# Score products from three bf16 parts in one stack, and from two fp32r parts in stacks on two row halves

**Trace summary.** The page is one execution under the profiler, slowest core; times in us unless marked ns, Lnnn a source line. Parts: engine busy times, 40 slices in busy tenths (PEclk is TensorE's granted clock), DMA queues, the critical chain, the costliest instruction groups (busy, mean ns, idle before and its releaser), DMA issues.

```text
span 107.6 us, 1931 instructions; the slowest of 8 cores (106.1 to 107.6 us)
## 1 busy us (share of the span) xinstructions
PE 94.9 (88%) x667; PEld 72.4 (67%) x667; DVE 77.8 (72%) x184; ACT 51.9 (48%) x108; POOL 46.4 (43%) x69
## 2 busy tenths in 40 slices
PE   4968499999999799998999999999999999999900
PEld 1315498898878454553656659978888978898700
DVE  2474869689999969965495991838993386827991
ACT  4955484994124867977766629381031302031200
POOL 5878715449700030002399900072658728440220
PEclk9999859999999999999999999999999999999995
DMA  0897488997770830000000000000000000000022
GB/s 12 173 247 245 126 174 249 261 187 229 212 208 29 289 112 3 0 5 0 11 0 0 3 6 0 0 0 0 0 0 0 0 9 0 0 0 0 0 97 97
DMA packets 7188, 8.03 MB, mean 75 GB/s; under 512 B 1554, under 2 KB 5413, under 8 KB 7179
## 3 DMA queue, kind: packets, MB, share of 16 engines
q1 hardware_dynamic: 6800, 7.45, 25.5%
q0 software_dynamic: 352, 0.45, 1.4%
q10 hardware_dynamic: 27, 0.01, 0.0%
HBM read 4.11 MB, written 0.52 MB: 43 GB/s over the span
## 4 chain that ended last, share of the span: by engine, by line
PE 48%; DVE 23%; issue 9%; DMA 7%; POOL 6%; SPq 2%; ACT 1%; POOLq 1%; DVEq 0%
DVE row_max L1016 12%; DMA xt<-in_xt 7%; PE o_bank L516 6%; PE s_bank L399 5%; PE o_bank L399 4%; POOL qk_room L1399 4%; PE m_bank L483 4%; PE x_bank L390 3%; PE m_bank L567 3%; PE o_bank L390 3%; PE s_bank L503 3%; DVE qf L1075 2%; PE o_bank L539 2%; PE x_bank L539 2%; PE s_bank L610 2%
## 5 line engine op out<-in xcount | busy, mean ns | idle before, releaser
L1016 DVE TENSOR_REDUCE row_max<-m_bank 128x2 f32<-128x512 f32 x32 | 20.1, 683 | 2.3 <-PE m_bank L483 2.2
L798 ACT ACTIVATE probs<-s_bank 128x512 f32<-128x512 f32 x25 | 14.4, 596 | 6.3 <-PE s_bank L503 6.1
L483 PE MATMUL m_bank<-k_stack,q_stack 97*128 97x256 bf16 x64 | 12.4, 276 | 1.0 <-DVE row_max L1016 0.5
L503 PE MATMUL s_bank<-q_stack,k_stack 100*128 100x256 bf16 x50 | 9.0, 274 | 0.4 <-DMA q_stack<-top_t 0.2
L1399 POOL TENSOR_TENSOR qk_room<-qk_room 128x448 f32<-128x448 f32 (+2 forms) x6 | 5.4, 904 | 7.4 <-DVE qk_room L1118 7.2
L516 PE MATMUL o_bank<-probs,v_ones 128*32 128x256 f32 x128 | 8.6, 385 | 0.0
L428 PE MATMUL o_bank<-warm 128*128 128x512 bf16 x17 | 6.2, 533 | 2.4 <-DVE warm L1182 1.4
L1390 POOL TENSOR_TENSOR state_in<-far_in,mod_n 128x512 f32<-128x512 f32 (+1 forms) x4 | 4.1, 1056 | 9.0 <-DVE mod_n L1089 9.0
L483 PEld LDWEIGHTS m_bank<-k_stack,q_stack 97*128 97x128 bf16 x64 | 4.5, 99 | 4.0 <-DVE row_max L1016 3.0
L1399 POOL TENSOR_TENSOR qk_room<-qk_room,v_self 128x384 f32<-128x384 f32 (+3 forms) x8 | 5.8, 721 | 2.3 <-DVE v_self L1118 1.4
L1380 POOL TENSOR_TENSOR self_pv<-v_self,self_p 128x512 f32<-128x512 f32 x2 | 2.5, 1240 | 9.7 <-issue 9.7
(11 more groups left out here) (286 smaller groups left out, 279.4 us busy)
## 6 DMA issues: line engine op xcount, KB each, us to landing
q_stack<-qk_room SPq DMA_DIRECT2D x12, 128.0 KB, 3.2
k_stack<-qk_room SPq DMA_DIRECT2D x9, 128.0 KB, 2.4
x2t<-in_x2t SPq DMA_DIRECT2D x2, 258.0 KB, 6.5
xt<-in_xt SPq DMA_DIRECT2D x2, 258.0 KB, 8.2
wg<-in_wg SPq DMA_DIRECT2D x1, 512.0 KB
out<-result SPq DMA_DIRECT2D x4, 128.0 KB, 1.8
k_stack<-qk_room POOLq DMA_DIRECT2D x3, 128.0 KB, 2.7
soma_room<-in_wq SPq DMA_DIRECT2D x1, 256.0 KB, 4.3
```

What stands on the lines that cost most here:

```text
L483: last = mm(dst[:, T * t:T * t + T], q_stack[b][rows, slot(h), blk(t)], k_stack[b][rows, slot(h), :], start=True, stop=True)
L503: last = mm(dst[:, T * k:T * k + T], k_stack[b][rows, slot(h), blk(k)], q_stack[b][rows, slot(h), :], start=True, stop=True)
L798: fn(probs[:, h % 8, :, :], halves(bank_of[f"a{h}", b]), ACT.Exp, scale=SCALE).then_inc(probs_ready.sem, 1)
L1016: v.reduce_max(row_max[b][:, :, h], halves(bank_of[f"m{h}", b]), AX.X).then_inc(max_ready.sem, 1)
```

**Old kernel.**

- time, median of 3 runs: 108.37 us (108.16 to 109.69)
- profiled execution: time; span of its slowest core: 109.44 us; 107.6 us
- spans of the eight cores: 106.1 to 107.6 us
- TensorE busy: 94.9 us, 88% (667 products)
- VectorE / ScalarE / GpSimd busy: 77.8 / 51.9 / 46.4 us
- row maxima, VectorE: 32, 20.1 us
- maximum products, TensorE: 64, 12.4 us

**Computes.**

```python
query = seq2 + b_self                       # seq2 = fside, seq1 = x
key = concatenate([seq1 + b_prev, seq2 + b_self], 1)
value = concatenate([seq1, seq2], 1)
q, k, v = (project to 16 heads)(query @ Wq + bq, key @ Wk + bk, value @ Wv + bv)
score_prev = einsum('bhqd,bhkd->bhqk', q, k[:, :, :l1]) * SCALE      # masked by seq_len1
score_self = (q * k[:, :, l1:]).sum(-1, keepdims=True) * SCALE
weights = softmax(concatenate([score_prev, score_self], -1))
x = x + (weights[..., :-1] @ v[:, :, :l1] + weights[..., -1:] * v[:, :, l1:]) @ Wo + bo
ctx = causal_ema(x, tau_ctx)
gated = x * sigmoid(concatenate([x, ctx]) @ Wg.T + bg)
mod = 0.5 + sigmoid(gelu(x @ Wn1.T + bn1) @ Wn2.T + bn2)             # 16 modulators
traces = vmap(lambda tau, m: causal_ema(gated * m[..., None], tau))(tau_raws, mod)
temporal = einsum('dbtc,dc->btc', traces, softmax(blend, axis=0))
gate = sigmoid(temporal @ Wtemp.T + btemp)
out = (gelu(x @ Wsoma.T + bsoma) * gate) @ Wout.T
x = x + layernorm(out) * gamma + beta
```

**Modification.** Queries and keys become two fp32r parts, of which three pairs are kept. A head takes 64 rows: even heads lie on rows 0 to 63 of the stacks and odd heads on rows 64 to 127, and rows that hold nothing are zeroed. The DMAs go by block of eight heads. The maximum products of two heads, or the maximum product of one head and the score product of another on the other half, are issued in turns; the first five score products are issued twice. Maxima use four banks for the first 14 heads. The top is transposed as float32 and split by a rounding write to fp32r and a difference from the bank. The split by a cut of the bits (VectorE) and a copy becomes a rounding write to fp32r and a difference for inputs, weights, near weights and modulators. The projections take their parts in the order in which they come to be, and fewer warming products are issued. The blend's softmax moves behind the last maximum.

```diff
-TOP_BITS = -(1 << 12)
-
-PARTS = ((0, 0), (0, 1), (1, 0), (1, 1), (0, 2), (2, 0))
-MASK_ROW = DH * len(PARTS)
-TOP_ROW = MASK_ROW + 1
-NPARTS = 3
...
+HALF = P // 2
+PARTS = ((0, 0), (0, 1), (1, 0))
+STEP = len(PARTS) + 1
+MASK_ROW, TOP_ROW = STEP - 1, 2 * STEP - 1
+NPARTS = 2
+QUADS = H // NB // 2
+TOPS = 2 * NPARTS * QUADS
+TOP_COLS = 72
...
+ALONE = 5
...
-        def part_of(room, n):
-
-            two = room[:, n // 2, :, :].bitcast(BF16).rearrange("p k t -> p (k t)").rearrange("p (n x) -> p n x", n=2)
-            return two[:, n % 2, :].rearrange("p (k t) -> p k t", k=NB)
-
...
-        q_part, k_part = ([[part_of(room, at + n) for n in range(NPARTS)] for room in qk_room] for at in (0, NPARTS))
-        q_stack, k_stack = each("q_stack", [P, H, T], BF16), each("k_stack", [P, H, T], BF16)
+        q_part, k_part = ([[room[:, at + n, :, :].bitcast(F32R) for n in range(NPARTS)] for room in qk_room]
+                          for at in (0, NPARTS))
+        q_stack, k_stack = each("q_stack", [P, QUADS, NB, T], F32R), each("k_stack", [P, QUADS, NB, T], F32R)
...
+        four = [m_bank[0], s_bank[1], s_bank[0], m_bank[1]]
+        uses += [(f"m{n % H}", n // H, four[n % 4] if n in FOUR else m_bank[n % 2], (max_ready, n // H, n % H + 1))
+                 for n in range(B * H)]
...
+        def half_of(h):
+            return HALF * (h % 2)
+
+        def place(h):
+
+            return h % 8 // 2, h // 8
+
+        def score_col(h):
+
+            return H // NB * (h // 8) + QUADS * (h % 2) + h % 8 // 2
 
...
+        masks, tops_at = slice(MASK_ROW, P, HALF), slice(TOP_ROW, P, HALF // NPARTS)
...
+            wait(eng, ready, b, e + 1)
+            for at, pairs in enumerate(PARTS):
...
-            def by_block(name, done, b, weights, rows, each_block, es=range(NB), ks=range(NB)):
-
-                for e in es:
-                    if b == 0:
-                        dst = bank(f"{name}{e}", b)[:, 0:TX]
-                    else:
-                        dst = (bank(name, b) if e == 0 and 0 in ks else bank_of[name, b])[:, T * e:T * e + T]
-                    n = TX if b == 0 else T
-                    split_product(dst, done, [lambda k, p=p: p[:, k, blk(e)] for p in weights],
-                                  [lambda k, p=p: p[:, k, 0:n] for p in rows], ks, each_block or e == NB - 1)
+            def by_parts(name, done, b, weights, rows, order, each_block):
+
+                n = TX if b == 0 else T
+                for es in ((0, 1),) if b == 0 else ((0,), (1,)):
+                    for i, (w, r, needs) in enumerate(order):
+                        for need in needs:
+                            pe.wait_ge(need, 1)
+                        for e in es:
+                            if b == 0:
+                                dst = (bank_of[f"{name}{e}", b] if i else bank(f"{name}{e}", b))[:, 0:TX]
+                            else:
+                                dst = (bank_of[name, b] if i or e else bank(name, b))[:, T * e:T * e + T]
+                            for k in range(NB):
+                                last = mm(dst, weights[w][:, k, blk(e)], rows[r][:, k, 0:n], start=(i == 0 and k == 0),
+                                          stop=(i == len(order) - 1 and k == NB - 1))
+                            if i == len(order) - 1 and (each_block or e == NB - 1):
+                                last.then_inc(done.sem, 1)
 
             def q_of(b):
-                pe.wait_ge(x2_copied[b], 1)
-                pe.wait_ge(x2_rested[b], 1)
-                by_block("q", pe_q, b, wq_parts, x2_parts[b], True)
+                first = (x2_copied[b],) if b else (wq_copied, x2_copied[b])
+                by_parts("q", pe_q, b, wq_parts, x2_parts[b],
+                         ((0, 0, first), (1, 0, (wq_rested,)), (0, 1, (x2_rested[b],))), True)
 
             def k_of(b):
-                pe.wait_ge(x_copied[b], 1)
-                pe.wait_ge(x_rested[b], 1)
-                by_block("k", pe_k, b, wk_parts, x_parts[b], True)
-
-            def ks_of(b, es=range(NB), ks=range(NB)):
-                by_block("ks", pe_ks, b, wk_parts, x2_parts[b], False, es, ks)
+                first = (x_copied[b],) if b else (wk_copied, x_copied[b])
+                by_parts("k", pe_k, b, wk_parts, x_parts[b],
+                         ((0, 0, first), (1, 0, (wk_rested,)), (0, 1, (x_rested[b],))), True)
+
+            def ks_of(b):
+                by_parts("ks", pe_ks, b, wk_parts, x2_parts[b], ((0, 0, ()), (1, 0, ()), (0, 1, ())), False)
 
...
             def max_scores(b, h):
 
+                if h % 8 == 0:
+                    pe.wait_ge(q_stacked[h // 8][b], 16 * len(PARTS))
+                    pe.wait_ge(k_stacked[h // 8][b], 16 * len(PARTS))
                 if h == 0:
-                    pe.wait_ge(q_stacked[b], 16 * len(PARTS))
-
-                    pe.wait_ge(k_stacked[b], 16 * (len(PARTS) if b else len(PARTS) - NPARTS))
-                    pe.wait_ge(k_high_stacked, 16 * NPARTS)
                     pe.wait_ge(mask_stacked[b], 16)
-                    pe.wait_ge(stack_consts[b], 32)
+                    pe.wait_ge(const_stacked[b], 32)
                 dst = bank(f"m{h}", b)
-                rows = slice(0, MASK_ROW + 1)
-                for t in range(NB):
-                    last = mm(dst[:, T * t:T * t + T], q_stack[b][rows, slot(h), blk(t)], k_stack[b][rows, slot(h), :],
+                rows = slice(half_of(h), half_of(h) + HALF)
+                q, e = place(h)
+
+                def one(t):
+                    return mm(dst[:, T * t:T * t + T], q_stack[b][rows, q, e, blk(t)], k_stack[b][rows, q, e, :],
                               start=True, stop=True)
-                last.then_inc(pe_max.sem, 1)
+                return one, pe_max.sem
 
             def top_rows(b, e):
 
-                wait(pe, top_chain, b, 6 * e + 6)
+                wait(pe, top_chain, b, 4 * e + 2)
                 dst = bank(f"top{e}", b)
                 for t in range(NB):
-                    last = tr(dst[0:TOP_PADS * H // 2, P // 2 * t:P // 2 * t + P // 2].bitcast(BF16),
-                              top_part[b][:, t, e, :, :].rearrange("p r h -> p (r h)"), ident_b[:, :])
+                    last = tr(dst[0:TOP_COLS, blk(t)], top[b][:, e, t, :], ident[:, :])
                 last.then_inc(pe_top.sem, 1)
 
             def scores(b, h):
                 if h % 8 == 0:
                     pe.wait_ge(max_stacked[h // 8][b], 16)
                 dst = bank(f"a{h}", b)
-                rows = slice(0, TOP_ROW + NPARTS)
-                for k in range(NB):
-                    last = mm(dst[:, T * k:T * k + T], k_stack[b][rows, slot(h), blk(k)], q_stack[b][rows, slot(h), :],
+                rows = slice(half_of(h), half_of(h) + HALF)
+                q, e = place(h)
+
+                def one(k):
+                    return mm(dst[:, T * k:T * k + T], k_stack[b][rows, q, e, blk(k)], q_stack[b][rows, q, e, :],
                               start=True, stop=True)
-                last.then_inc(pe_score.sem, 1)
+                return one, pe_score.sem
+
+            def again(product):
+
+                for n in range(NB):
+                    product[0](n)
+
+            def side_by_side(*products):
+
+                for n in range(NB):
+                    for one, done in products:
+                        last = one(n)
+                        if n == NB - 1:
+                            last.then_inc(done, 1)
 
...
-            for _ in range(3):
+            pe.wait_ge(x2_in[0], 16)
+            for _ in range(2):
                 keep_warm(o_bank[1])
-            pe.wait_ge(wq_copied, 1)
-            pe.wait_ge(wq_rested, 1)
             q_of(0)
-            pe.wait_ge(wk_copied, 1)
-            pe.wait_ge(wk_rested, 1)
             k_of(0)
             ks_of(0)
-            for _ in range(2):
-                keep_warm(m_bank[1])
             q_of(1)
-            for _ in range(2):
...
+            for n in range(0, LAG - 1, 2):
+                side_by_side(max_scores(0, n), max_scores(0, n + 1))
+                if n == 10:
+                    top_rows(0, 0)
+                for m in (n, n + 1):
+                    product_of, b, ns, ks = after_max[m]
+                    product_of(b, ns, ks)
+                if n == 6:
+                    self_of(1)
+            side_by_side(max_scores(0, LAG - 1))
+            for m in (LAG - 1, LAG):
+                product_of, b, ns, ks = after_max[m]
+                product_of(b, ns, ks)
+            for s in range(B * H):
+                n = s + LAG
+                if s == 4:
+                    top_rows(0, 1)
                 if n < B * H:
-                    max_scores(n // H, n % H)
-                    if n == 10:
-                        top_rows(0, 0)
-                    if n == 0:
-                        pe.wait_ge(wv_copied, 1)
-                        pe.wait_ge(wv_rested, 1)
-                    if n in after_max:
```

(151 more changed lines are left out.)

314 lines of the change are left out of this document (135 added, 179 removed).

**Predicted.** The first half, up to the last row maximum, was taken as the bound: a chain at the start, then mostly VectorE. 108.4 less 1.5 (start) less net 1.0 (mixed steps) gave 105.9 us, range 103.3 to 108.5.

**Outcome.** Change in run time: +9.7%.

The changed kernel takes 119.82 us (118.96 to 120.15, 4 runs) against 108.5 us of the kernel before on the same chip: a ratio of 1.097, 95% interval 1.082 to 1.112. It is slower by 11.3 us. The profiled execution took 119.58 us, the span of its slowest core is 117.8 us.

A forecast was written before the change was run, and what follows sets the result against it.

The forecast's parts named there:

- The start: Chain from landed key rows to the first maximum product: bit cut 0.60 and two warming pairs of 0.45 us removed, 1.5 us saved.
- The steps ahead of the first score: The 15 steps with maximum products before the first score product; the forecast sum has no term for them.
- The mixed steps: 17 steps with a maximum and a score product: overlap on row halves saves about 1.8 us, limited by VectorE's idle time.
- the longer way of the top rows: Copy, difference from the bank, then DMA for each group of eight heads: 0.8 us lost, leaving net 1.0 us gained.
- TensorE's work after 60 us: Second half of the kernel: TensorE is full, 10.00 of 10 us, with work that doesn't change.
- the cuts of the near weights' bits: VectorE work after 60 us, removed by the change: claimed to give nothing because TensorE is full there.
- The way to the other side: Late top rows stop the maxima too, 1 us for each of four groups; TensorE's clock may drop: 110.8 us; slower 0.12.
- the doubled scores: Score products issued twice in the first half; counted without a separate size in the slower case of 110.8 us.

**Why the prediction was wrong.**

The prediction was 105.9 us (103.3 to 108.5), with 0.12 for slower; measured were 119.8 against 108.5 us.

The main cause of the measured outcome is idle time of TensorE in the attention stage, counted twice. The changed kernel brings the top rows (the maxima that the scores are reduced by) to their DMA 0.7 to 2.0 us later per group of eight heads, and the blend's rows late, so TensorE stands still for 1.3 to 1.7 us at a time. At full clock the changed kernel takes 3.9 us more (110.0 against 106.1 us), of which removing the lateness gave back 2.4. And on six of the eight cores the granted clock falls to 0.50, 1.2 GHz, in stretches of some 3 to 17 us. All but one of them begin in such a wait or shortly behind it. They cost the slowest core 7.8 us more.

Putting the blend's softmax back ahead of the maxima gave 5.3 us, finishing the split of the top rows sooner gave 2.9 us, and both together gave 7.4 us (112.4 us). With warming products, whose results nobody reads, ahead of the same waits, all eight cores of the profiled execution kept full clock in that stage and lay within 1.8 us of each other; in its three other executions two cores lost clock, and the median was 118.7 us. Making only the top rows late in the kernel before, without any fp32r score product, took it from 108.4 to 119.0 us, at a clock of 0.938 to 0.968.

Point by point:

- The start was to gain 1.5 us, by the bit cut and two pairs of warming products taken off the path. It gained 2.5 us at full clock (first maximum product at 19.0 instead of 21.5 us). The direction was right, and the size was more than allowed for.
- The steps ahead of the first score were taken as unchanged. They took 13.0 instead of 10.7 us and gave nearly all of the start back. This was missing from the sum. What exactly takes it wasn't tried alone. The trace shows VectorE held 0.9 us in one operation (below), the difference of the first top rows put between two maxima (0.47 us), and TensorE at 0.66 us a head where it took 0.59, which is longer than the 0.61 us at which maxima followed each other.
- The mixed steps were to gain 1.8 us from products that overlap on two row halves, less 0.8 us for the longer way of the top rows. This is the step that failed. The halves do overlap, but TensorE's products weren't what a step waited for: the last maximum product comes 1.5 us later, and issuing the two products of a step one after the other instead of in alternation changed nothing (119.4 us). The 0.8 us for the longer way is what its two operations take (0.36 and 0.46 us), without the queues that they stand in: the difference stood behind two maxima (1.2 us) on an engine that had been busy 8.88 of 10 us. For the second group of heads the way took 2.0 us more. Reading where an operation lands in the order of its engine would have shown it from the diff.
- The move of the blend's softmax behind the last maximum was not priced at all. It cost 1.5 us at full clock (110.0 against 108.5 us with it put back).
- That TensorE's work after 60 us stays was right: 50.9 us from the first sequence's output projection to the end before, 51.1 after. So was that the cuts of the near weights' bits bring nothing there.
- The way to the other side was named in part: late top rows and a lower clock, with 110.8 us and a small chance. That late top rows would now stop the maxima too was no change, since in the kernel before the score of a step was issued ahead of its maximum and stopped it as well. The 110.8 us held 4 us of waits and the doubled scores, and nothing for the clock. So the clock is the term that was missing, at up to 7.8 us: the kernel before was read as a kernel at full clock, and not as one that keeps it while its waits are short (0.6 us at most for TensorE's products in this stage). Its slowest core had already shown the effect: it read 0.83 from 14 to 20 us, behind an idle time of 1.8 us.

The Trainium skill (TensorE: Matmul & The Clock Gate, section What's actually happening) says that TensorE's clock is held back by default and that activity releases it. The traces agree: full clock on all eight cores of the profiled execution in which the waits were filled with products, half clock behind many of the waits elsewhere. By that rule a wait has to be priced with a stretch at half speed behind it. Sixteen value products took 1.00 us at full clock and 1.87 us behind a wait, so the price here was 0.87 us for each 16 of them.

What stays open: with both repairs the kernel is still 4.0 us slower than before (112.4 against 108.4 us). At full clock 1.5 us of the 3.9 remain (107.6 against 106.1 us). On those two cores the first score starts at the same time, the last maximum product 0.6 us later and the output projection 1.5 us later, and no run took that apart; the doubled products of the first five scores weren't tried singly either. And which of the waits is followed by a fall differs from core to core with the same program: in the changed kernel low stretches begin at 40 to 41 us on three cores and at 50 to 55 us on five, and on two cores there is none. On the slowest core one began at 33.5 us, behind pauses of 0.7 and 0.5 us alone. The runs show where the falls are, and not why there.

**What to carry to other kernels.**

Where an intermediate result gets a longer way across engines, price its place in each engine's fixed order and not its operations: 0.8 us of work became up to 2.0 us of delay, and moving one call by two places and another by one took part of it back. Where TensorE runs at full clock with little idle time, treat each new wait of the size seen here (1.3 to 1.7 us) as if it might halve the clock behind it, on the worst of all cores, since the slowest sets the time. And compare the cores first: a spread of 7.8 us, where seven of eight had lain within 0.1 us, points to the clock before any row does.

**What was unexpected of the hardware.**

Products on the two row halves overlap whether they are issued in alternation or not: heads 0 and 1 start 0.01 us apart in both orders. So with the order "both products of head 0, then both of head 1" the first product of head 1 starts at 19.43 us and the second of head 0, issued before it, at 19.64 us.

On the same half the next product follows only 0.22 us later in these steps, where full-height fp32r products follow each other 0.12 us apart, so four half-height products take 0.43 us up to the next full one. Nothing is gained by them there. Two heads with the same six full-height products between them take 1.33 us from pair to pair (18.98 to 20.31), and they took 1.18 us as bf16 products of 97 rows (21.50 to 22.68). Core 1 after, then before:

```profile
18.98 0.38 PE L510 MATMUL m_bank<-k_stack,q_stack 64*128 64x256 f32 x1
...
20.31 0.38 PE L510 MATMUL m_bank<-k_stack,q_stack 64*128 64x256 f32 x1
```

```profile
21.50 0.39 PE L483 MATMUL m_bank<-k_stack,q_stack 97*128 97x256 bf16 x2
...
22.68 0.40 PE L483 MATMUL m_bank<-k_stack,q_stack 97*128 97x256 bf16 x2
```

In the mixed steps, where two pairs followed each other at once, 0.12 us between pairs was seen as well.

An operation of 0.17 us took 1.07 us on VectorE. The tile's view, core 1 after (duration ns min/median/max):

```profile
L1043 DVE TENSOR_TENSOR top<-row_max,self_score x8: 161/172/1065, 25.5 to 48.3; 128x16 f32<-128x16 f32 x8
```

The long one runs from 25.5 us to just behind 26.5 us. There an elementwise product on GpSimd ends that began at 25.02 and has both operands in SBUF as well:

```profile
25.02 1.50 POOL L1367 TENSOR_TENSOR far_in<-far_in,consts 128x768 f32<-128x768 f32 x1 [1.02 <-ACT far_in L922]
```

The Trainium skill (SBUF — State Buffer, section Summary: rules for kernel authors) says that a VectorE operation with two SBUF inputs and a GpSimd operation that reads SBUF block each other, the second until the first is through. The trace agrees with it here, 0.9 us in the steps where the start's gain was lost; no run took it away alone.
